# Constants split around a turn, and outer products of one token half between the inner products of the other

## What was changed

Three things. Behind F1, `WARM["F1"]` falls from 14 constants to 4. Between the two halves of the turn of B, as many (4) are added. And in F1 and L1 the order of TensorE's work changes from inner 0, inner 1, outer 0, outer 1 (0 and 1 are the halves of the tokens) to inner 0, the first two slices of inner 1, outer 0, the last two slices of inner 1, outer 1. F2 has one half and keeps its order. The other engines' code is as before.

```diff
--- before.py
+++ after.py
@@ -79,7 +79,7 @@
 FIRST_TEST, LAST_TEST = 1, 32
 VALUES_IN, BIAS_IN = 5, 12
 RAMP_WARM = (0, 1, 1, 1, 1, 1)
-WARM = {"start": 14, "first": 4, "step": 2, "end": 3, "context": 2, "norm": 10, "F1": 14, "sparse_qk": 2, "sparse": 10, "L1": 24}
+WARM = {"start": 14, "first": 4, "step": 2, "end": 3, "context": 2, "norm": 10, "F1": 4, "sparse_qk": 2, "sparse": 10, "L1": 24}
 
 
 
@@ -615,6 +615,8 @@
                 if name == "turn":
                     for h in range(2):
                         turn_half(h, x1n if k == "L1" else xn[k], f"T_{k}", f"xnT_{k}", ready=f"xn_{k}")
+                        if k == "B" and h == 0:
+                            keep_warm(wide[1], WARM["F1"])
                     if k == "F2":
 
                         pe.wait_ge(sem("own_ready"), 3)
@@ -704,20 +706,19 @@
                         pe.wait_ge(sem("x1_ready"), T)
                     if k == "F2":
                         pe.wait_ge(sem("act_L1"), 2 * FT)
-                    for h in range(parts):
+
+                    def into(h, slices):
+
                         pe.wait_ge(sem("own_turned" if k == "F2" else f"xnT_{k}"), h + 1)
                         tokens = xn_ownT[:, :] if k == "F2" else xnT[k][:, tokens_of(h)]
-                        for f in range(FT):
+                        for f in slices:
                             last = pe.matmul(hidden_at(k, h, f), w_in[:, f * P:(f + 1) * P], tokens,
                                              start=True, stop=True)
                             if k == "F2" or f % 2:
                                 last.then_inc(sem(f"hid_{k}"), 1)
-                    pe.wait_ge(sem("exp_done"), ITEMS * (1 if k == "F1" else 2))
-                    if k == "F2":
-                        pe.wait_ge(sem("y1_ready"), T)
-                    else:
-                        take("pv", ({"L1": "y1_ready", "F1": "x_ffn1"}[k], tiles))
-                    for h in range(parts):
+
+                    def out_of(h):
+
                         for f in range(FT):
                             pe.wait_ge(sem(f"act_{k}"), FT * h + f + 1)
                             for i in tiles_of(h):
@@ -725,6 +726,18 @@
                                                  start=(f == 0), stop=(f == FT - 1))
                                 if f == FT - 1:
                                     last.then_inc(sem(f"ffn_{k}"), 1)
+
+                    into(0, range(FT))
+                    pe.wait_ge(sem("exp_done"), ITEMS * (1 if k == "F1" else 2))
+                    if k == "F2":
+                        pe.wait_ge(sem("y1_ready"), T)
+                        out_of(0)
+                    else:
+                        take("pv", ({"L1": "y1_ready", "F1": "x_ffn1"}[k], tiles))
+                        into(1, range(FT // 2))
+                        out_of(0)
+                        into(1, range(FT // 2, FT))
+                        out_of(1)
                     if k != "F2":
                         keep_warm(wide[1], WARM[k])
```

## What the kernel has to compute

```python
x = L0_attn_a_x                                             # 4 x 512 x 128, f32
x = x + attn_a(layernorm(x))                                # 16 heads of 8
x = x + ffn(layernorm(x))                                   # "F1"
x = x + attn_b(layernorm(x))                                # "B", with the feed-forward "L1"
x = x + ffn(layernorm(x))                                   # "F2"

def ffn(h):
    scores = einsum('bsd,d->bs', h, w_router)
    top_scores, top_idx = top_k(scores, 256)                # of 512 tokens
    update = sigmoid(top_scores) * (gelu(selected @ W1 + b1) @ W2 + b2)     # W1 128 x 512
    return h with update added at top_idx

def attn_b(src):
    fused = sig * dense_attention(src) + (1 - sig) * sparse_attention(src)  # top 102 of 512 kept
    x = layernorm(src + fused) * ln1_g + ln1_b
    ff = relu(x @ ff1_w.T + ff1_b) @ ff2_w.T + ff2_b                        # 128 x 512 x 128
    return layernorm(x + ff) * ln2_g + ln2_b
```

## Baseline

| what | value |
|---|---|
| median of 3 runs | 249.58 us (248.1 to 265.81) |
| the profiled execution's own time | 249.42 us |
| its span (slowest core) | 247.6 us; the cores 243.0 to 247.6 us |
| mean granted TensorE clock of the cores | 0.958 to 0.993 |
| busy: PE, DVE, ACT, POOL | 233.1, 181.7, 148.3, 81.4 us |
| constants (L498) | 154, 43.5 us |
| chain that ended last | PE 67%, DVE 14%, ACT 7% |
| outer products (L724) in that chain | 2% |
| inner products (L711) in that chain | 4% |

### Its profile

How to read it: one execution, slowest core, us unless ns; L and a number is a source line. 1 busy time by engine, 2 the same in 40 slices (tenths; PEclk the granted TensorE clock), 3 DMA queues, 4 the chain that set the end, 5 groups by cost and what they waited for, 6 DMA issues and landing times.

```text
span 247.6 us, 4829 instructions; the slowest of 8 cores (243.0 to 247.6 us)
## 1 busy us (share of the span) xinstructions
PE 233.1 (94%) x1797; PEld 139.6 (56%) x1797; DVE 181.7 (73%) x391; ACT 148.3 (60%) x334; POOL 81.4 (33%) x224
## 2 busy tenths in 40 slices
PE   7899999999999899999989999999999987989975
PEld 2427667666765459633555545455556443959554
DVE  6389687667752169487798889899998999582855
ACT  2313666566656417184899999999999461406012
POOL 5200006000000040400666666666666567020330
PEclk9999999999999799999999999999999999799979
DMA  6910000000000000000000000000000000000000
GB/s 110 266 60 0 3 3 1 3 0 4 0 3 0 0 3 0 0 3 0 3 0 4 0 3 0 0 3 1 4 0 3 1 0 3 0 0 3 0 0 21
DMA packets 1654, 3.13 MB, mean 13 GB/s; under 512 B 352, under 2 KB 1248, under 8 KB 1632
## 3 DMA queue, kind: packets, MB, share of 16 engines
q1 hardware_dynamic: 1632, 2.83, 4.7%
HBM read 2.70 MB, written 0.13 MB: 11 GB/s over the span
## 4 chain that ended last, share of the span: by engine, by line
PE 67%; DVE 14%; ACT 7%; issue 4%; POOL 3%; DMA 3%; SPq 0%; DVEq 0%; ACTq 0%
PE low L563 15%; PE sbank L539 14%; PE pv L597 11%; PE sbank L498 6%; ACT junk L807 4%; PE sbank L711 4%; DMA w_first<-in_first 3%; ACT pT L755 2%; PE low L724 2%; PE pv L580 2%; DVE W L936 2%; PE low L639 1%; DVE top L938 1%; PE sbank L673 1%; PE pv L583 1%
## 5 line engine op out<-in xcount | busy, mean ns | idle before, releaser
L912 DVE TENSOR_REDUCE mpad<-sbank 128x2 f32<-128x1024 f32 x64 | 77.6, 1221 | 22.7 <-PE sbank L539 22.2
L755 ACT ACTIVATE pT<-low 128x512 f32<-128x512 f32 x128 | 69.6, 593 | 35.6 <-PE low L563 34.9
L563 PE MATMUL low<-qp,kx 32*128 32x256 f32 x512 | 87.9, 400 | 1.6 <-ACT pT L755 1.6
L539 PE MATMUL sbank<-kx,qm 32*128 32x512 f32 x256 | 72.3, 634 | 0.0
L563 PEld LDWEIGHTS low<-qp,kx 32*128 32x128 f32 x512 | 58.5, 184 | 11.4 <-ACT pT L755 5.1
L807 ACT ACTIVATE junk<-E,cand 128x512 bf16<-128x512 f32 x62 | 44.6, 724 | 1.8 <-POOL cand L411 1.2
L498 PE MATMUL sbank<-warm 128*128 128x512 bf16 x154 | 43.5, 400 | 1.4 <-POOL warm L382 1.4
L597 PE MATMUL pv<-pT,vp 128*32 128x256 f32 x512 | 35.6, 399 | 1.6 <-DVE ctxt L889 1.6
L539 PEld LDWEIGHTS sbank<-kx,qm 32*128 32x128 f32 x256 | 21.0, 183 | 21.0 <-issue 18.1
L498 PEld LDWEIGHTS sbank<-warm 128*128 128x128 bf16 x154 | 13.2, 102 | 23.8 <-issue 14.3
L597 PEld LDWEIGHTS pv<-pT,vp 128*32 128x32 f32 x512 | 14.0, 112 | 18.3 <-issue 10.4
(11 more groups left out here) (202 smaller groups left out, 275.2 us busy)
## 6 DMA issues: line engine op xcount, KB each, us to landing
w_B<-in_B SPq DMA_DIRECT2D x1, 896.0 KB, 10.6
row_pack<-in_rows SPq DMA_DIRECT2D x1, 704.0 KB, 7.8
w_A<-in_A SPq DMA_DIRECT2D x1, 576.0 KB, 9.0
x<-in_x SPq DMA_DIRECT2D x2, 128.0 KB, 3.3
w_first<-in_first SPq DMA_DIRECT2D x1, 206.0 KB, 6.4
out<-x_out SPq DMA_DIRECT2D x2, 64.0 KB, 1.6
colp<-in_colp SPq DMA_DIRECT2D x1, 0.5 KB, 10.6
own_at<-in_own_at SPq DMA_DIRECT2D x1, 1.0 KB, 10.2
```

The costliest lines, as they stand in the source:

```text
L539: last = pe.matmul(sbank[n % 2][:, c, :], qm[g][lines, tokens], kx[K_OF[g]][lines, :], start=True, stop=True)
L563: last = pe.matmul(low[:, item % ST_BANKS, kt % 2 * HALF:(kt % 2 + 1) * HALF], kx[K_OF[g]][lines, kt * P:(kt + 1) * P], qp[u % 2][lines, : ...
L755: act.activation(pT[u % 2][:, j, 2 * a:2 * a + 2, :], low[:, n % ST_BANKS, :].rearrange("p (k q) -> p k q", q=HALF), ACT.Exp, scale=SCALE) ...
L912: dve.tensor_reduce(lines[:, p % 2 * 2:p % 2 * 2 + 2, ONES_AT[g]], sbank[step % 2][:, :, :], AX.X, ALU.max, negate=True).then_inc(sem("max ...
```

## On the chip

Faster: a run takes 0.75% less time than it did.

| what | before | after |
|---|---|---|
| median of 13 runs each | 248.51 us (248.1 to 265.81) | 247.11 us (245.88 to 254.0) |
| ratio, 95% interval | | 0.9925 [0.9907, 0.9943] |
| profiled execution, own time | 249.42 us | 250.2 us |
| spans of its cores | 243.0 to 247.6 us | 241.5 to 248.4 us |
| chain that ended last (core 0 in both): PE, DVE, ACT | 67%, 14%, 7% | 74%, 13%, 2% |

The kernel became faster by 0.75%, or 0.0075 x 248.51 = 1.86 us, with 1.4 to 2.3 us in the interval. The medians differ by less, because they include a few disturbed executions that the ratio leaves out, and the profiled execution after the change is one of them: its core 0 took 248.4 us with a mean granted clock of 0.945. The last two rows of the table come from that core, so its 74% and its longer constants say nothing of the change.

What follows compares the result with a forecast made beforehand. Chains of waits were taken to bound the kernel, VectorE setting the pace behind the first feed-forward and TensorE in the middle one; -0.2 - 0.9 - 0.5 = -1.6 us gave 248.0 us, between 246.2 and 250.2 us.

Steps and rivals of the forecast that it cites:

- 0.9 us from L1's order: Middle feed-forward: four of 16 inner records moved behind the first half's outer products let its sums start 0.9 us earlier.
- perhaps 0.5 us from the clock: Before the last feed-forward's turn: idle time shrinks from 1.23 to about 0.3 us, returning perhaps 0.5 us on the slowest core.
- the projections come 0.1 to 0.3 us earlier: Behind the first feed-forward: with four constants, then four more, second turn and projections come 0.1 to 0.3 us earlier at most.
- the first feed-forward's earlier outer products gain nothing: First feed-forward: VectorE sets the pace without idle time, so outer products there 0.9 us earlier gain nothing.
- The way to a slower kernel: Behind the first feed-forward: about 1.2 us idle halves projection speed on some core, 1.5 to 2 us more, about 250.5 us.

## Review

### Why the prediction was right in its sum, and where its terms were off

The forecast was 1.6 us less, from 249.58 us (the median of three runs) to 248.0 us: 0.2 us from the constants (TensorE's filler products on zeros) behind the first feed-forward, 0.9 us from the new order of products in the middle one, L1, and 0.5 us from TensorE's clock in the last one, F2. The kernel went from 248.51 to 247.11 us, and the ratio 0.9925 [0.9907, 0.9943] says 1.86 us less. The direction and the size held. Two of the three terms were too small: measured one by one the three come to 0.57, 0.87 and 1.0 us, or 2.4 us, where 1.86 us was measured. That the forecast sum came so close is in part luck.

**The main cause is the new order in the middle feed-forward L1**, in two steps. With this order alone, in L1 alone, the kernel took 245.8 in place of 248.34 us, 0.9904 [0.9887, 0.9920] of the time before, which is all of the gain. First, the outer products of the first token half no longer stand behind the last two inner slices of the second, and VectorE starts its sums 4.43 us after L1's first inner product in place of 5.30 us, on every core. Second, the chain from there to the last turn (the transpose of the normalised tiles ahead of the last feed-forward) moved up against the 24 constants, whose end stayed where it was. TensorE's idle time before that turn shrank from 1.23 to 0.37 us, and the granted clock in the last feed-forward no longer fell to its 1.2 GHz level, as it had on 4 of 8 cores.

**The step "0.9 us from L1's order" was right for the stage**: 0.87 us. It came from the count of records moved, 4 of 16 in 3.63 us, and from VectorE's idle time, which ended with the first half's outer products. In the time its worth hung on the clock. With the idle time before the last turn closed, the new order took the ratio from 0.9958 (old order, 28 constants) to 0.9904, or 1.3 us. With that idle time left open, by 20 constants, it stood at 0.9994 [0.9973, 1.0014], at most 0.7 us, with the low clock on 5 of 8 cores in place of 4. Why so little was left there no run shows.

**The step "perhaps 0.5 us from the clock" was right in kind and too small.** Four more constants in the kernel before closed the same idle time and changed nothing else; the low clock was gone from all eight cores, and the kernel took 247.58 in place of 248.33 us, ratio 0.9958 [0.9929, 0.9987], or about 1.0 us. Four fewer constants with L1's new order alone opened it again: 248.08 us, ratio 0.9994 against 0.9904 with 24, or 2.2 us (1.6 to 2.9 us when the two intervals are combined), with the low clock on 5 of 8 cores. A core that it hits takes 10.98 to 11.15 us from the last turn to its end, where the others take 9.35 to 9.50 us, so it costs 1.6 to 1.7 us there; the score products take 1.92 in place of 1.03 us. The prediction put only "perhaps 0.5 us" on the slowest core without a working, though the window that it showed, 0.69 for 4 us, stands for 4 x (1 - 0.69) = 1.2 us of lost clock. With the old order the gain in the time, 1.0 us, is smaller than the price on one core, because the time is that of the slowest of eight: before the change the longest core (247.6 us) was hit, and the longest that was not took 246.3 us, so that execution could gain 1.3 us at most. The Trainium skill says in "TensorE: Matmul & The Clock Gate", Part 1, that the low level is the default, that activity releases it, and that the window in which activity is watched is free-running and doesn't start anew with the kernel. By that rule the same gap can fall differently in it on each core; the traces fit this and do not prove it: 16 of 32 cores fell with about 1.2 us of idle time before the turn, and 16 did not.

**The step "the projections come 0.1 to 0.3 us earlier" was mis-sized.** The step took the second half's turn, and with it the projections of the second attention, to be held by the four constants between the two turns. The second turn did come no earlier (0.16 us behind its tiles, before 0.14 us), but what had held the first projection was another wait, for ScalarE's copy of the turned first half (0.35 us of idle time on TensorE, 0.87 us behind the tiles). With the first turn 0.95 us earlier, against those tiles, that copy runs under the constants, the first projection starts 0.38 us behind the tiles, and the projections end 3.13 us behind the normalised tiles in place of 3.70 us, 0.57 us sooner on every core. In the time this hardly shows: with the constants alone the kernel took 247.75 against 248.33 us, 0.9983 [0.9957, 1.0009].

**The step "the first feed-forward's earlier outer products gain nothing" was right.** From the scores to the first update it is 6.73 us before and after, since VectorE has no idle time ahead of it. With the first feed-forward in its old order and L1 in the new one the gain was as large (0.9904).

**The way to a slower kernel did not come.** It was that the idle time behind the first feed-forward's four constants would lower the clock in the projections. TensorE is idle there for 1.03 us, nearly as long as the gap before the last turn, but in all windows read there the granted clock stayed at 1.00, and the projections took the same 3.13 us on all 24 cores of the three kernels that have these constants.

**What stays open.** The three parts come to 2.4 us, where 1.86 us was measured; the 1.0 us alone has an interval of 0.3 to 1.8 us, so this may be noise. But the order alone (0.9904 and 0.9911) was no slower than order and constants together (0.9925), and in the mean span of all cores they are alike, 243.0 to 243.1 us. The 0.57 us is there on the quick cores and missing on the slow ones: in the executions that the ratios use a quarter of the spans lie at or below 242.0 us after the change and 242.6 us with the order alone, but the longest core takes 244.9 us on average after the change and 244.0 and 244.4 us in the two kernels with the order alone. A possible place is the second attention, B: in the profile after the change two cores of 8 have a stretch of 13 us or more at the low clock there and end last (248.4 and 245.3 us). In the windows of core 0 it looks like this, with TensorE recorded as busy throughout:

```profile
195.00:208.00 13.00, 13.00 (x67) 5.17 (x65) 9.35 (x21) 3.00 (x6) 9.54 (x7) 0.56 0.00 1
```

Stretches of that length stand on 4 of 24 cores in the kernels with the new constants and on 2 of 40 in those without, too few to call it their doing. Nor is it settled why 20 constants behind L1 cost 2.2 us with the old constants behind the first feed-forward and nothing measurable with the new ones (0.9907 [0.9875, 0.9938]). The low clock stood on 3 of 8 cores there and cost each of them the same 1.6 to 1.7 us, in the slowest of five executions (247.46 us); for the other four (245.18 to 246.18 us) no trace tells how many cores fell. That the moment at which a core comes to the gap is shifted by what lies before it was argued and not tried.

### What to carry to other kernels

Before reordering work in a chain of small stages, look for the one engine whose idle time ends with the product you can move up: behind L1 that was VectorE waiting 4.79 us, and moving 0.87 us of products started its sums 0.87 us sooner; behind F1 VectorE had no idle time, and the same edit gave nothing. Look also at how far the fillers reach towards the next real product: ahead of the last turn the clock fell on half of the cores with 1.2 us left open and on none with 0.37 us, and a shortened chain closes such a gap by itself, as four more fillers do. Not every gap does harm (1.03 us behind F1 did none), so each has to be tried. When the time is that of the slowest core, look at every core: a fall on some of them can take most of the gain.

### What the hardware showed that I had not expected

- A gap of 1.23 us before the last turn, with 0.43 us between its halves, was followed by the low level on 16 of 32 cores, and one of 0.37 us with the same 0.43 us on none of 32. A core that fell ended 1.6 to 1.7 us later. Four more products of 0.22 us on zeros made a kernel 1.0 us faster.
- A gap of 1.03 us behind the first feed-forward, with constants and projections close behind it, was followed by the low level on none of 24 cores.
- TensorE can stand as busy in the trace for 13 us at a granted clock of 0.56, as in the window above; being busy did not bring the clock back at once.
